# A spectral transform folded a second time, in a kernel of one LSTM layer and one frequency-domain layer

**Profiler page.** One profiled execution on the slowest core, in us unless ns is written; L12 is line 12 of the kernel. 1 busy time (PEld: TensorE's weight loads), 2 busy tenths in 40 slices (PEclk: granted clock), 3 DMA queues, 4 the chain that ended last, 5 costly groups with the idle time before them and its releaser, 6 DMA issues.

```text
span 220.2 us, 2782 instructions; the slowest of 8 cores (218.8 to 220.2 us)
## 1 busy us (share of the span) xinstructions
PE 212.7 (97%) x957; PEld 172.5 (78%) x957; DVE 143.0 (65%) x299; ACT 95.2 (43%) x152; POOL 35.7 (16%) x56
## 2 busy tenths in 40 slices
PE   7999999999999999999999999999999999999990
PEld 5557888888789889888888888888888888888880
DVE  3636589999896593754793299716980387225964
ACT  3558669763574503434411453146311642236060
POOL 4100000314000040000050003300330014001283
PEclk9999999999999999999999999999999999999999
DMA  5999999943310033322234214350236002310024
GB/s 119 190 302 264 327 352 301 341 191 95 88 64 0 3 93 96 112 85 45 74 115 137 58 51 108 130 143 0 69 106 162 0 23 78 85 58 0 0 81 157
DMA packets 20536, 25.89 MB, mean 118 GB/s; under 512 B 2085, under 2 KB 11557, under 8 KB 20266
## 3 DMA queue, kind: packets, MB, share of 16 engines
q1 hardware_dynamic: 20226, 25.31, 38.6%
q10 hardware_dynamic: 296, 0.40, 0.5%
HBM read 18.89 MB, written 6.82 MB: 117 GB/s over the span
## 4 chain that ended last, share of the span: by engine, by line
PE 82%; DVE 6%; POOL 4%; DMA 3%; issue 2%; ACT 1%; SPq 1%; POOLq 0%; DVEq 0%
PE psum L497 71%; PE psum L622 2%; POOL y_late L1330 2%; PE psum L580 2%; PE psum L578 2%; PE psum L579 2%; DMA gate_c<-blocks_h 2%; DMA blocks_h<-gate_io 1%; PE psum L633 1%; SPq L383 1%; POOL y_rstd L1311 1%; PE psum L466 1%; DVE x_bn L957 1%; DVE h_tile L1042 1%; PE psum L634 1%
## 5 line engine op out<-in xcount | busy, mean ns | idle before, releaser
L1311 POOL TENSOR_TENSOR h_rstd<-h_ve,minus_half 128x1 f32<-128x1 f32 x8 | 5.3, 663 | 94.9 <-DVE h_ve L961 94.9
L1311 POOL TENSOR_TENSOR x_rstd<-x_ve,minus_half 128x1 f32<-128x1 f32 x16 | 13.6, 848 | 33.1 <-DVE x_ve L961 33.1
L1004 DVE TENSOR_TENSOR left_lo<-xn,left_hi 128x512 fp32r<-128x512 f32 x5 | 3.5, 690 | 22.6 <-ACT left_hi L747 22.6
L784 ACT COPY psum<-bias_all 128x512 f32<-128x512 f32 x28 | 16.5, 591 | 0.8
L497 PE MATMUL psum<-w_hi,left_hi 128*128 128x512 f32 x60 | 16.7, 395 | 0.0
L497 PE MATMUL psum<-w_hi,left_lo 128*128 128x512 f32 x60 | 16.5, 391 | 0.0
L497 PE MATMUL psum<-w_lo,left_hi 128*128 128x512 f32 x60 | 16.2, 392 | 0.0
L755 ACT CAST left_hi<-gate_c 128x512 fp32r<-128x512 f32 x6 | 3.7, 620 | 26.8 <-DMA gate_c<-blocks_h 26.8
L497 PE MATMUL psum<-u_hi,left_hi 128*128 128x512 f32 x56 | 15.1, 392 | 0.0
L497 PE MATMUL psum<-u_lo,left_hi 128*128 128x512 f32 x56 | 15.1, 392 | 0.0
L772 ACT ACTIVATE gate_c<-psum 128x512 f32<-128x512 f32 x8 | 4.8, 600 | 23.8 <-PE psum L497 23.8
(11 more groups left out here) (169 smaller groups left out, 507.6 us busy)
## 6 DMA issues: line engine op xcount, KB each, us to landing
w_lo_raw<-w SPq DMA_DIRECT2D x4, 512.0 KB, 14.3
u_lo_raw<-u SPq DMA_DIRECT2D x4, 512.0 KB, 15.1
stage<-spectrum SPq DMA_DIRECT2D x2, 1024.0 KB, 16.9
blocks_x<-xn SPq DMA_DIRECT2D x7, 256.0 KB, 2.0
x<-blocks_x SPq DMA_DIRECT2D x28, 64.0 KB, 2.5
blocks_h<-gate_io SPq DMA_DIRECT2D x6, 256.0 KB, 2.2
gate_c<-blocks_h SPq DMA_DIRECT2D x24, 64.0 KB, 2.2
blocks_x<-gate_f SPq DMA_DIRECT2D x5, 256.0 KB, 2.0
```

The costliest lines, as they stand in the source:

```text
L784: act.copy(psum[:, bank_of(t, g), :], bias_all[:, g, :]).then_inc(seeded[bank_of(t, g)], 1)
L1004: dve.tensor_sub(*lo_views(left_lo[side], left_hi[side], "x", t)).then_inc(x_lo_ready, 1)
L1311: pool.tensor_tensor(r[:, t, :], ve[:, t, :], minus_half[:], ALU.pow).then_inc(ready, 1)
```

**Starting point.**

| what | us |
|---|---|
| time, median of 3 runs (221.25 to 221.97) | 221.37 |
| the profiled execution's own time | 221.88 |
| its span, slowest core | 220.2 |
| TensorE busy (97%) | 212.7 |
| TensorE weight loads busy (78%) | 172.5 |
| VectorE busy (65%) | 143.0 |
| ScalarE busy (43%) | 95.2 |
| GpSimd busy (16%) | 35.7 |

**Computes.**

```python
def _lstm(input_seq, w, u, bias):                    # 8 steps, 1024 rows, 512 features
    x_proj = jnp.einsum('sbi,ih->sbh', input_seq, w) + bias
    def step(carry, xp_t):
        h_prev, c_prev = carry
        g = xp_t + h_prev @ u                        # (1024, 2048)
        gates = jax.nn.sigmoid(g[:, :3 * H])
        c_cand = jnp.tanh(g[:, 3 * H:])
        ig, fg, og = (gates[:, :H], gates[:, H:2 * H], gates[:, 2 * H:])
        c = fg * c_prev + ig * c_cand
        h = og * jnp.tanh(c)
        return ((h, c), h)
    ...

def _ffn(x, w_freq_real, w_freq_imag, bias):
    w = jax.lax.complex(w_freq_real, w_freq_imag)
    x_freq = jnp.fft.fft(x, axis=-1)
    y_freq = jnp.einsum('bnd,do->bno', x_freq, w)
    return jnp.real(jnp.fft.ifft(y_freq, axis=-1)) + bias

x = x + _layernorm(_lstm(_layernorm(x), w, u, lstm_bias))
x = x + _layernorm(_ffn(_layernorm(x), w_freq_real, w_freq_imag, ffn_bias))
```

**Modification.** Rows and columns of the spectrum are reordered on the host (even frequencies first), and the table of cosines and sines is folded a second time: its four row chunks span 130, 128, 256 and 128 columns, where they spanned 258, 258, 512 and 256. `m_unfold` and `x2_fold` fold twice, through a new tile `halves`; its spare columns and a small filler tile put operands at multiples of 64 bytes. x2(0) is folded between the two halves of the unfolding of M, and the second half of M's splitting comes in the next step. The bias rows are padded with zeros from 4 to 128 rows. h(1) is turned by TensorE and not by DMA. Five zero products ahead of `x_part(0, I)` are gone, one of six warm-up products moves behind the first bias products; `turn_x2(T - 1)` moves into `feed_forward(T - 2)`; ScalarE and VectorE take some splits in another order.

```diff
-    spans = [(0, half + 2)] * (half // P) + [(0, D)] + [(half, D)] * (half // P - 1)
+    spans = [(P, 2 * P + 2), (0, P), (P, 3 * P), (3 * P, D)]
...
-            bias_hi = sb("bias_hi", [4, H], F32R, loading)
-            bias_lo = sb("bias_lo", [4, H], F32R, loading)
-            pick = sb("pick", [4, 4, P], F32R, loading)
+            bias_hi = sb("bias_hi", [P, H], F32R, loading)
+            bias_lo = sb("bias_lo", [P, H], F32R, loading)
+            pick = sb("pick", [P, 4, P], F32R, loading)
...
-        turned_by_dma |= {("h", t) for t in range(1, T - 1)}
+        turned_by_dma |= {("h", t) for t in range(2, T - 1)}
...
-        WARM_PRODUCTS = 6
+        WARM_PRODUCTS = 5
...
+        def by_quarter(row):
+            quarters = row.rearrange("p (a b n) -> p a b n", a=2, b=2)
+            return quarters[:, :, 1, :], quarters[:, :, 0, :]
...
             def feed_forward(t):
...
                         add_to(bank, hi[:, k, :], m_lo[:, k, columns])
+                    if t == T - 2:
+                        turn_x2(T - 1)
                     pe.wait_ge(x2_lo_ready, t + 1)
...
             spread_bias(C)
+            fill(1, H_BANK)
...
             first_c_parts()
-            fill(5, X_BANK)
             x_part(0, I)
...
                     x_part(t + 1, I)
+                    if t == 1:
+                        turn_h(1)
                     x_part(t + 1, F)
...
             def x2_fold(t):
                 dve.wait_ge(xn2_ready, t + 1)
+                ...
+                dve.tensor_copy(halves[:, :, 0:HALF + 1:HALF], xn2[:, 0:D:P].rearrange("p (i h) -> p h i", h=2)
+                                ).then_inc(x2_halved, 1)
+                dve.tensor_add(halves[:, 0, 1:HALF], xn2[:, 1:HALF], xn2[:, D - 1:HALF:-1]).then_inc(x2_halved, 1)
+                dve.tensor_sub(halves[:, 1, 1:HALF], xn2[:, 1:HALF], xn2[:, D - 1:HALF:-1]).then_inc(x2_halved, 1)
+                dve.wait_ge(x2_halved, 4 * t + 1)
+                dve.tensor_scalar_mul(halves[:, 1, HALF:HALF + 1], xn2[:, 3 * P:3 * P + 1], -1.0).then_inc(x2_halved, 1)
+                dve.wait_ge(x2_halved, 4 * (t + 1))
                 wait_tile_free("x2", t, x2_turned, x2_lo_ready)
-                dve.tensor_copy(x2[:, 0:D:HALF], xn2[:, 0:D:HALF]).then_inc(x2_folded, 1)
-                dve.tensor_add(x2[:, 1:HALF], xn2[:, 1:HALF], xn2[:, D - 1:HALF:-1]).then_inc(x2_folded, 1)
-                dve.tensor_sub(x2[:, HALF + 1:D], xn2[:, 1:HALF], xn2[:, D - 1:HALF:-1]).then_inc(x2_folded, 1)
+                sums, differences = by_quarter(x2[:])
+                dve.tensor_add(sums, halves[:, :, 0:P], halves[:, :, HALF:P:-1]).then_inc(x2_folded, 1)
+                dve.tensor_sub(differences, halves[:, :, 0:P], halves[:, :, HALF:P:-1]).then_inc(x2_folded, 1)
...
             def m_unfold(n):
...
-                dve.tensor_copy(m[:, 0:D:HALF], bank[:, 0:D:HALF]).then_inc(m_unfolded, 1)
-                dve.tensor_add(m[:, 1:HALF], bank[:, 1:HALF], sine[:, 1:HALF]).then_inc(m_unfolded, 1)
-                dve.tensor_sub(m[:, D - 1:HALF:-1], bank[:, 1:HALF], sine[:, 1:HALF]).then_inc(m_unfolded, 1)
+                dve.tensor_copy(halves[:, :, P], bank[:, HALF:D:P]).then_inc(m_halved, 1)
+                dve.tensor_add(halves[:, :, 0:P], first, second).then_inc(m_halved, 1)
+                dve.tensor_sub(halves[:, :, HALF:P:-1], first, second).then_inc(m_halved, 1)
+                dve.wait_ge(m_halved, 3 * (n + 1))
+                dve.tensor_copy(m[:, 0:D:HALF], halves[:, 0, 0:HALF + 1:HALF]).then_inc(m_unfolded, 1)
+                dve.tensor_add(m[:, 1:HALF], halves[:, 0, 1:HALF], halves[:, 1, 1:HALF]).then_inc(m_unfolded, 1)
+                dve.tensor_sub(m[:, D - 1:HALF:-1], halves[:, 0, 1:HALF], halves[:, 1, 1:HALF]).then_inc(m_unfolded, 1)
...
+            dve.memset(bias_hi.bitcast(F32)[:], 0.0).then_inc(bias_cleared, 1)
+            dve.memset(bias_lo.bitcast(F32)[:], 0.0).then_inc(bias_cleared, 1)
             x_stats(0)
...
                         fold_rows(0)
-                        h_lo(t)
                         fold_columns(0)
                         fold_columns(1)
+                        h_lo(t)
...
                     if t == 2:
                         m_unfold(0)
-                        for n in range(KC):
-                            if n + 1 < KC:
-                                m_unfold(n + 1)
-                            m_lo_part(n)
+                        m_unfold(1)
+                        m_lo_part(0)
+                        m_lo_part(1)
                         x2_part(0)
                         turn_blocks("x2", 0)
+                        m_unfold(2)
+                        m_unfold(3)
```

More of the change, by code:

```diff
@@ L36, in basis_columns @@
 def basis_columns(D):
-    half = D // 2
-    spans = [(0, half + 2)] * (half // P) + [(0, D)] + [(half, D)] * (half // P - 1)
+    assert D == 4 * P
+    spans = [(P, 2 * P + 2), (0, P), (P, 3 * P), (3 * P, D)]
     starts = [sum(b - a for a, b in spans[:r]) for r in range(len(spans) + 1)]
@@ L150, in build @@
         xn = sb("xn", [P, D])
+        halves = sb("halves", [P, 2, HALF + 8])
         bias_all = sb("bias_all", [P, 4, H])
@@ L165, in build @@
             g_lo = [sb(f"g_lo{j}", [P, D], F32R, making_g) for j in range(KC)]
-            m_sin = sb("m_sin", [P, 2, HALF], F32, making_g)
+            m_second = sb("m_second", [P, 2, HALF], F32, making_g)
         xn2 = sb("xn2", [P, D])
@@ L175, in build @@
             t_hi_raw, t_hi = raw_and_rounded("t_hi", [P, STARTS[-1]], transforming)
+            sb("fill_basis", [P, 8], F32, transforming)
             t_lo_raw, t_lo = raw_and_rounded("t_lo", [P, STARTS[-1]], transforming)
         x_after = sb("x_after", [P, T - X_FIRST - 1, D])
-        sb("fill_after", [P, 2 * (STARTS[-1] + 4) - (T - X_FIRST - 1) * D])
         with ExitStack() as folding:
@@ L253, in build @@
         pick_ready = sem("pick_ready")
+        bias_cleared = sem("bias_cleared")
         bias_hi_ready = sem("bias_hi_ready")
@@ L278, in build @@
         m_done = sem("m_done")
-        m_sin_ready = sem("m_sin_ready")
+        m_second_ready = sem("m_second_ready")
+        m_halved = sem("m_halved")
         m_unfolded = sem("m_unfolded")
@@ L314, in build @@
         xn2_ready = sem("xn2_ready")
+        x2_halved = sem("x2_halved")
         x2_folded = sem("x2_folded")
@@ L482, in turn_x2 @@
             def turn_x2(t):
-                pe.wait_ge(x2_folded, 3 * (t + 1))
+                pe.wait_ge(x2_folded, 2 * (t + 1))
                 at_least(pe, x2_lo_ready, t)
@@ L543, in first_c_parts @@
                 pe.wait_ge(x_hi_ready, 2)
-                c_products(1, 0)
-                c_products(1, 1)
+                bank = psum[:, bank_of(1, C), :]
+                for k in range(KC // 2):
+                    add_to(bank, left_hi[1][:, k, :], w_hi[C][:, k, :])
+                for k in range(KC // 2):
+                    add_to(bank, left_hi[1][:, k, :], w_lo[C][:, k, :])
+                pe.wait_ge(x_lo_ready, 2)
+                for k in range(KC // 2):
+                    add_to(bank, left_lo[1][:, k, :], w_hi[C][:, k, :])
                 spread_bias(I)
@@ L558, in h_part @@
                 pe.wait_ge(h_hi_ready, t)
[L559 to L565, removed]
+                for ks in (range(KC // 2), range(KC // 2, KC)) if t == 1 else [range(KC)]:
+                    for k in ks:
+                        if t == 1:
+                            wait_split_hi(load, k)
+                        add_to(bank, hi[:, k, :], u_hi[g][:, k, :])
+                    pe.wait_ge(h_lo_ready, t)
+                    for k in ks:
+                        add_to(bank, lo[:, k, :], u_hi[g][:, k, :])
                 for k in range(KC):
@@ L577, in basis_products @@
                 c = HALF if r == OPENING else a
-                pe.matmul(bank[:, a:b], hi, right_hi, start=start, stop=False)
-                pe.matmul(bank[:, c:b], hi, t_lo[:, s + c - a:s + b - a], start=False, stop=False)
-                return pe.matmul(bank[:, a:b], lo, right_hi, start=False, stop=stop)
+                pe.matmul(bank[:, a:b], hi, right_hi, start=start, stop=False, skip_group_check=True)
+                pe.matmul(bank[:, c:b], hi, t_lo[:, s + c - a:s + b - a], start=False, stop=False,
+                          skip_group_check=True)
+                return pe.matmul(bank[:, a:b], lo, right_hi, start=False, stop=stop, skip_group_check=True)
             OPENING = KC // 2
@@ L590, in g_chunks @@
                     mm = basis_products(psum[:, M_BANKS[j], :], f_hi[:, r, columns], f_lo[:, r, columns], r,
-                                        r == OPENING, r == KC - 1)
+                                        r != 0, r != OPENING)
                 return mm
@@ L634, in spread_bias, with turn_h @@
                 pe.matmul(bank, row, bias_lo[:], start=False, stop=True).then_inc(bias_spread, 1)
-            def turn_h0():
-                pe.wait_ge(h_ready, 1)
```

(132 more changed lines are left out.)

5 lines of the change are left out of this document (removed).

**Predicted.** TensorE, busy 97% of the span, was taken to bound the kernel: 4.1 + 1.15 + 0.8 - 0.35 = 5.7 us leave its list, 1.3 come back, net 4.4, so 217.0 us, range 215.2 to 218.9.

**Effect.** The kernel now needs 0.55% less time.

The changed kernel takes 220.25 us (median of 22 runs) beside 221.5 for the kernel before in the same runs: a ratio of 0.9945, 95% interval 0.9934 to 0.9957. That is 1.2 us less, clear of noise, but outside the range of 215.2 to 218.9 and a quarter of the 4.4 us that were forecast.

The account below looks back on a forecast made before the run.

Parts of the forecast that it names:

- 5.7 us leave its list: Sum on TensorE: 4.1 from make_g and make_m, 1.15 zero products, 0.8 bias products, less 0.35 for turning h(1).
- 1.3 us come back in the tail and behind make_m: VectorE's longer work returns 0.7 us at the last tile and 0.6 us in waits behind make_m.
- TensorE bounds the kernel and no wait stands before it from 13 us on: Until the tail, what leaves TensorE's list is worth its full price, if the other engines keep up; busy 97%.
- 0.6 us for all behind make_m: Allowance for waits behind make_m: VectorE has about 5 us more there, and the work hiding h(2)'s turn is shorter.
- make_g and make_m lose 4.1 us: Eight column blocks each fall from about 1.65 to 1.14 us, with 128-column products at 0.09 us each.
- with 0.11 2.5: If a 128-column product in make_g and make_m takes 0.11 us, not 0.09, 2.5 us leave instead of 4.1.
- The five zero products and the bias products give 1.95 us: Removing the zero products saves TensorE 1.15 us; three pairs of padded bias products save about 0.8.
- Turning h(1) costs 0.35 us: Turning h(1) on TensorE adds 0.35 us to its list, the price of four products of 128 columns.
- The tail takes 0.7 us, by the longer fold of the last tile: VectorE's fold grows near 1 us; at the last tile, where it feeds GpSimd's last subtractions, 0.7 us come back.
- The other side: Narrow products save only 1.8 us; VectorE's 12 us more delay x_lo(4), h(3) and tail by 5: about 223; slower, chance 0.06.

**Why the prediction was wrong.**

The forecast was 217.0 us: TensorE is busy 97% of the time, 5.7 us leave its list, 1.3 us come back in the tail and behind make_m. Measured were 220.25, 1.2 us less than before by the ratio, so 3.2 us of the forecast are missing.

**The main cause.** The gain on TensorE's list is real, and most cores lose a large part of it in waits for the state h, at one or both of two places. The time is that of the slowest core.

The first place is h(1). The change lets TensorE turn it (ready at 50 us on the slowest core), but puts the copy of the spectrum's edge row, which waits for VectorE's row fold, ahead of it in ScalarE's list, and so it is taken at 56.45 us and TensorE waits 1.5 us. Six of the eight cores lost 1.3 to 1.7 us there.

The second is h(3), which comes through VectorE and a DMA turn. In the profiled execution of the changed kernel no core waited for it. In those of four runs that kept the second fold (h(1) taken first; the spectrum asked for later; both; the last turn moved) two to four of the eight cores lost 0.6 to 1.8 us there. On these cores the DMA turn of x2(0), whose lo half stands ahead of h(3) in VectorE's list, took 6.7 to 7.5 us, and h(3)'s own turn 7.2 to 8.4; on the other cores of these runs they took 5.3 to 6.1 (6.8 on one) and 5.3 to 6.1. With VectorE folding once x2(0)'s turn is asked for 2.7 us earlier behind make_m and 0.9 us less work stands between its lo half and h(3): turns of up to 9.8 us then cost one core 0.4 us and the others nothing.

With h(1) taken first alone the kernel reached a ratio of 0.9902, with VectorE folding once alone 0.9917, with both 0.9833: 218.09 us, all cores of the profiled execution between 215.1 and 215.8 us, against 0.9945 for the change, where the quickest core had 215.1 and the slowest 218.6. So some 2.5 of the missing 3.2 us go with what these two edits take away. The waits do not hide each other: where the last turn was moved, the slowest core lost over 1.6 us at each. But taking one away leaves the cores that have the other. The run with both still has the longer tail, and since VectorE folds once in it, its output is not the reference's: it prices the second fold and does not offer a kernel. The remaining 0.7 us are the balance of the sizes below.

**Point by point.**

- *TensorE bounds the kernel and no wait stands before it from 13 us on.* This was the step that failed: that TensorE was busy 97% of the time was read as room. Already in the kernel before, the chain of waits of the slowest core leaves TensorE at 43.8 us and comes back at 57.6 (start us, us, what), through h(1) and its DMA turn:

```profile
49.19 2.44 DMA blocks_h<-gate_io
53.43 3.48 DMA gate_c<-blocks_h
56.93 0.63 ACT left_hi L755
57.60 2.58 PE psum L497 x10
```

  On four of the eight cores h(1)'s hi half was finished less than 0.1 us before TensorE used it, and on two of these TensorE waited 0.2 and 0.4 us. So a shorter list in front of h(1) could gain only as much as h(1) came earlier. In the changed kernel the first part behind h_part(1, O) began 2.4 us earlier on the mean core, and h(1)'s hi half only 0.3. The forecast had no wait at h(1) and 0.6 us for all behind make_m. The change moves the edge row's copy ahead of h(1)'s; it had only to be followed to what it waits for. The Trainium skill, in "TensorE: Matmul & The Clock Gate", section "Architectural detail: the array is 16× 32×32, not 1× 128×128", says that the queues of ScalarE and VectorE are strictly first in, first out; the trace agrees, with ScalarE idle for 8.57 us in front of the edge row, for the last 5.4 of which h(1) was ready.
- *make_g and make_m lose 4.1 us.* They lost 2.5: 5.36 us each, from 6.63 and 6.61. The price of 128 columns was taken from the transposes, 0.09 us, and is 0.11. The trace of before held the difference: a weight load of a transpose took 140 ns, one of these products 188. So the transpose was the wrong row to take the price from. The bound "with 0.11 2.5" was right; the likeliest case was not.

```profile
L466 PEld LDWEIGHTS psum<-ident,h_tile x4: 138/140/140, 32.0 to 32.4; 128*128 128x128 f32 x4
```

  That is the kernel before, its loads for turning h(0) (ns, least, median and most); the next is the changed kernel, three loads in make_g (start us, us), 0.11 us apart like the products:

```profile
68.18 0.19 PEld L592 LDWEIGHTS psum<-t_hi,f_hi 128*128 128x128 f32 x1
68.29 0.19 PEld L593 LDWEIGHTS psum<-t_lo,f_hi 128*128 128x128 f32 x1
68.40 0.19 PEld L595 LDWEIGHTS psum<-t_hi,f_lo 128*128 128x128 f32 x1
```

  The Trainium skill, same page, section "LDWEIGHTS (loading the stationary operand)", gives a load P/1.2 ns for P columns; for 128 columns that makes an estimate of 107 ns. The trace agrees with it by the spacing of 0.11 us, but not by the recorded durations, 0.19 us here and 0.14 for the transposes, which load 128 columns too and stood 0.09 us apart. That the loads set the pace of the narrow products is argued from the match of the spacing alone and is not shown; no run changed a load by itself.
- *The five zero products and the bias products give 1.95 us.* Up to the first part of gate I the mean core gained 3.2 us; about half a microsecond of that went again in small gaps by h_part(1, C). Part of the surplus is that two cores of before were behind from the start (last section); another part may be that ScalarE and VectorE split gate C's weights in another order, which no run took apart. It made good some of the error on make_g, by luck: with both waits removed TensorE's last product came 4.8 us earlier, beside 5.7 forecast.
- *Turning h(1) costs 0.35 us.* 0.45, from 11.0 to 11.45 us between x_part(2, C) and h_part(2, C), where nothing waits. With the edge row ahead of the hi half it bought next to nothing.
- *The tail takes 0.7 us, by the longer fold of the last tile.* 0.8 from TensorE's last product to the end of the span in the mean: right in size, wrong in its reason. With VectorE folding once this stretch stayed at 6.7 us or more (6.0 before); with the last turn put back ahead of feed_forward(6) it was 6.0 to 6.4. ScalarE takes x2(7) and only then norms three y tiles that GpSimd waits for, so a later turn is a later tail. (Five of the eight `feed_forward` stand at the end in both kernels, not three.) With the turn put back TensorE lost 0.3 us in front, and from h_part(7, C) to the end 0.3 us more than before were left, which were not taken apart.
- *The other side: narrow products as dear as those of 256 columns, and VectorE's 12 us more delay h(3) by 5.* make_g and make_m lost 2.5 us and not 1.8. VectorE got 9.8 us more. h(3) was made 17.7 us behind make_m on the mean core in both kernels, since x2(0)'s turn was asked for 0.5 us earlier and took less; with one fold in the new order it was 15.7. So the second fold costs h(3) 2 us of room, and its effect on the time is 2 us at most.

What stays open: why the DMA turns of x2(0) and h(3) took longer on some cores and in some executions than in others. From the issue of h(3)'s first pass to the hi half it took 5.3 to 8.4 us in all these runs, and 5.8 to 7.1 before, where TensorE came late enough for it.

**What to carry to other kernels.**

Before pricing a shorter list on the engine that bounds, measure how long each of its inputs has been lying there when it takes it (here less than 0.1 us at h(1), on half the cores); a gain larger than the smallest of these margins is a gain only up to it, unless the input comes earlier too, and the next margin down the line takes its share of what is left. When a copy is moved within an in-order engine's list, look up what it waits for, and what now stands behind it. On several cores the slowest decides: look at the spread of the cores and at the quickest one, which showed here what the change is worth without the waits (215.1 us, and 215.1 to 215.8 on all cores once they were removed).

**What the runs showed of the hardware that was not expected.**

- The late landings of h(3) that made TensorE wait came on neighbouring cores: 6 and 7 in two of the runs, 2 and 3 in one, 0 and 1 with 4 and 5 in another; on the same cores the last piece of x2(0) had landed late some 15 us earlier. What the members of a pair share was not tried.
- In the profiled execution of before, the cores 2 and 3 were the slowest because they started slowly: on core 2 products of 512 columns stood about 0.6 us apart from 5.7 to 11.3 us, later 0.23, and the trace's record of the full clock (2.4 GHz) begins at 11.1 and 10.8 us on these two and at 4.3 to 6.3 us on the others. TensorE had been busy from 1.5 us on all of them. After the change it begins at 4.4 to 7.3 us. One execution of each shows this; it was not tried again, and it is not needed for the main cause.
- A product with 4 rows in its stationary operand held up those around it: a pair of them took 0.66 us, and with the same rows padded to 128 by zeros 0.45. Other things changed with it; no run changed the padding alone.
